# Cross attention: one turn for four heads' maxima, masking on GpSimd, three probability buffers, output products at the end of the chunk

### Which function is being tuned?

```python
def _mha(q, k, v):                      # q (32, 100, 256), k = v = ctx (32, 1444, 256)
    ...
    scores = jnp.einsum('bhqd,bhkd->bhqk', qh, kh) / math.sqrt(hd)
    qi = jnp.arange(Sq)[:, None] + (Sk - Sq)
    ki = jnp.arange(Sk)[None, :]
    causal = ki <= qi
    scores = jnp.where(causal[None, None], scores, jnp.asarray(MASKED_BIAS, scores.dtype))
    attn = jax.nn.softmax(scores, axis=-1)
    out = jnp.einsum('bhqk,bhkd->bhqd', attn, vh)
```

### What does the change do?

The negated maxima of four heads now lie side by side in 12 contraction rows (three parts for each head), one matmul turns them together, and the rows of ones become four blocks that keep for each head its own three rows. The mask matmul of the probabilities is gone: GpSimd sets the masked probabilities of the last tile to zero after the exponential, for four heads in one instruction put between the first and the second step of splitting the next maxima. The mask matmul of the maxima covers 99 columns of the last tile and not 124. There are three buffers of probabilities, one for each chunk. The output products stand at the end of a chunk, two chunks after their scores, and the turns stand between the third and the fourth head's scores; the copy of the output on ScalarE moves from the row's first chunk to its second.

```diff
+    NEG_ROWS = 3 * FOUR
...
     def clear_ones(self, pool):
-        self.nc.gpsimd.memset(self.ones[:, :], 1.0).then_inc(self.cleared, 1)
+        nc, cleared = self.nc, Chain(pool, self.cleared)
+        cleared.begin(self.CONSTANTS - 3)
+        cleared(nc.gpsimd.memset(self.ones[:, :, :], 1.0))
+        cleared(nc.gpsimd.affine_select(out=self.ones[:, :, :], in_=self.ones[:, :, :], compare_op=ALU.is_ge, fill=0.0,
+                                        base=0, pattern=[[-3, FOUR], [0, CHUNK_COLUMNS]], channel_multiplier=1))
+        cleared(nc.gpsimd.affine_select(out=self.ones[:, :, :], in_=self.ones[:, :, :], compare_op=ALU.is_ge, fill=0.0,
+                                        base=2, pattern=[[3, FOUR], [0, CHUNK_COLUMNS]], channel_multiplier=-1))
...
-        probs = mem.sbuf("probs", [LAST, 2, FOUR, FOUR_Q])
+        probs = mem.sbuf("probs", [LAST, SLOTS, FOUR, FOUR_Q])
...
+                def exponentials_done(r, g):
+                    pool.wait_ge(probs_ready, FOUR * (GROUP_CHUNKS * r + CHUNKS * (g + 1)))
+                def mask_probs(r, g):
+                    view = probs[:, CHUNKS - 1, :, HIDES_AT // TILE * SEQ:FOUR_Q]
+                    nc.gpsimd.affine_select(out=view, in_=view, compare_op=ALU.is_ge, fill=0.0, base=REACH,
+                                            pattern=[[0, FOUR], [1, SEQ]], channel_multiplier=-1).then_inc(masked, 1)
-                def split_neg(r, g):
+                def split_neg(r, g, mask_of=None):
+                    if mask_of:
+                        exponentials_done(*mask_of)
...
-                    chain(plain(neg_parts[:, at, 0], neg_max[:, at]))
+                    part = neg_parts[:, g, STACK:ROWS].rearrange("q (h n) -> q n h", n=3)
+                    high = plain(part[:, 0], neg_max[:, at])
+                    if mask_of:
+                        high.then_inc(pool_chain_sem, 1)
+                        mask_probs(*mask_of)
+                        chain.settle()
+                    else:
+                        chain(high)
...
                     if i == 0:
-                        after(act, applied, GROUP_CHUNKS * b + CHUNKS * g + c - 1
-                              if not number(b) or GROUP_CHUNKS * b + CHUNKS * g + c >= 1 else 0)
+                        k = GROUP_CHUNKS * b + CHUNKS * g + c
+                        after(act, applied, max(k - SLOTS + 1, 0) if number(k) else k - SLOTS + 1)
...
-                            if (g, c) == (0, 0) and (not number(b) or b >= 1):
+                            if (g, c) == (0, 1) and (not number(b) or b >= 1):
                                 copy_out(b - 1)
...
-                    for i in range(FOUR):
-                        last = nc.tensor.transpose(bank[NEG_ROW:ROWS, i * SEQ:(i + 1) * SEQ],
-                                                   neg_parts[:, FOUR * g + i, :], ident_bf[0:SEQ, 0:SEQ])
-                    last.then_inc(neg_turned, 1)
+                    nc.tensor.transpose(bank[0:ROWS, 0:SEQ], neg_parts[:, g, :],
+                                        ident_bf[0:SEQ, 0:SEQ]).then_inc(neg_turned, 1)
...
-                            last = nc.tensor.matmul(max_ps[0:SEQ, 2 * pair + i, HIDES_AT:LAST_CHUNK],
-                                                    ident_bf[0:SEQ, 0:SEQ], hides_q[:, :], start=False, stop=True)
+                            last = nc.tensor.matmul(max_ps[0:SEQ, 2 * pair + i, HIDES_AT + REACH + 1:LAST_CHUNK],
+                                                    ident_bf[0:SEQ, 0:SEQ], hides_q[:, REACH + 1:LAST], start=False,
+                                                    stop=True)
...
-                        if t == TILES - 1:
-                            nc.tensor.matmul(target, ident_bf[0:LAST, 0:FULL], hides_bf[:, :], start=True, stop=False)
...
+                    if c == CHUNKS - 1:
+                        pe.wait_ge(masked, GROUPS * r + g + 1)
...
                 def apply_before(b, g, c):
-                    if c:
-                        apply(b, g, c - 1)
+                    if c == CHUNKS - 1:
+                        apply(b, g, 0)
                     elif g:
-                        apply(b, g - 1, CHUNKS - 1)
+                        apply(b, g - 1, c + 1)
                     elif not number(b) or b >= 1:
-                        apply(b - 1, GROUPS - 1, CHUNKS - 1)
+                        apply(b - 1, GROUPS - 1, c + 1)
...
                         for c in range(CHUNKS):
-                            scores_for_probs(b, g, c, 0)
-                            if coming:
-                                scores_for_max(n, ng, c, 0)
-                            scores_for_probs(b, g, c, 1)
+                            for i in range(FOUR):
+                                scores_for_probs(b, g, c, i)
+                                if i < PAIRS and coming:
+                                    scores_for_max(n, ng, c, i)
+                                if i == PAIRS:
+                                    unit(b, g, c)
                             apply_before(b, g, c)
-                            scores_for_probs(b, g, c, 2)
-                            if coming:
-                                scores_for_max(n, ng, c, 1)
-                            scores_for_probs(b, g, c, 3)
-                            unit(b, g, c)
```

More of the change, by code:

```diff
@@ L83, in __call__, with settle @@
         instruction.then_inc(self.sem, 1)
+        self.engine.wait_ge(self.sem, self.origin + self.n)
+    def settle(self):
+        self.n += 1
         self.engine.wait_ge(self.sem, self.origin + self.n)
@@ L174 @@
     PART_RUNS = ((0, 3), (3, 2), (5, 1))
-    CONSTANTS = 9
+    NEG_ROWS = 3 * FOUR
+    CONSTANTS = 10
     def __init__(self, nc, stack, x_tokens, ctx, parts_dram):
@@ L179, in __init__ @@
         self.x_tokens, self.ctx, self.parts_dram = x_tokens, ctx, parts_dram
-        groups, chunks, rows, value = HEADS // FOUR, CHUNKS, self.STACK + 3, HD + 1
+        groups, chunks, rows, value = HEADS // FOUR, CHUNKS, self.STACK + self.NEG_ROWS, HD + 1
         self.keys = [self.sbuf(f"keys{p}", [LAST, TILES, DIM]) for p in range(2)]
@@ L185, in __init__ @@
         self.hides = self.sbuf("hides", [LAST, SEQ])
-        self.hides_bf = self.sbuf("hides_bf", [LAST, SEQ], BF16)
         self.hides_q = self.sbuf("hides_q", [SEQ, LAST], BF16)
@@ L189, in __init__ @@
         self.zeros = self.sbuf("zeros", [128, 1])
-        self.ones = self.sbuf("ones", [rows - self.STACK, FOUR * CHUNK_COLUMNS], BF16)
+        self.ones = self.sbuf("ones", [self.NEG_ROWS, FOUR, CHUNK_COLUMNS], BF16)
         self.cleared = self.sem("cleared")
@@ L203, in clear_small @@
                                         base=reach, pattern=[[1, SEQ]], channel_multiplier=-1))
-        cleared(nc.gpsimd.tensor_scalar(self.hides_bf[:, :], self.hides[:, :], NEG, None, ALU.mult))
         cleared(nc.gpsimd.memset(self.hides_q[:, :], 0.0))
@@ L229, in load @@
         for g in range(HEADS // FOUR):
-            sp.dma_start(self.key_op[g][self.STACK:self.STACK + 3, :, :, :].rearrange("n c h w -> n c (h w)"),
-                         self.ones[:, :].unsqueeze(1).to_broadcast([3, CHUNKS, FOUR * CHUNK_COLUMNS])
-                         ).then_inc(self.ones_in, 16)
+            sp.dma_start(self.key_op[g][self.STACK:self.STACK + self.NEG_ROWS, :, :, :].rearrange("n c h w -> n c (h w)"),
+                         self.ones[:, :, :].rearrange("n h w -> n (h w)").unsqueeze(1)
+                         .to_broadcast([self.NEG_ROWS, CHUNKS, FOUR * CHUNK_COLUMNS])).then_inc(self.ones_in, 16)
         for p in range(2):
@@ L2278, in cross_attention_pass @@
     STACK = len(PARTS_Q) * HD
-    ROWS = STACK + 3
+    NEG_ROWS = 3 * FOUR
+    ROWS = STACK + NEG_ROWS
+    REACH = CTX - SEQ - (TILES - 1) * TILE
+    SLOTS = CHUNKS
     SCALE = float(HD) ** -0.5
@@ L2283, in cross_attention_pass @@
     keys, values, key_op, x_q = opening.keys, opening.values, opening.key_op, opening.x_q
-    hides, hides_bf, hides_q, floor, zeros = opening.hides, opening.hides_bf, opening.hides_q, opening.floor, opening.zeros
+    hides, hides_q, floor, zeros = opening.hides, opening.hides_q, opening.floor, opening.zeros
     keys_in, stacked, x_q_in, ones_in = opening.keys_in, opening.stacked, opening.x_q_in, opening.ones_in
@@ L2360, in cross_attention_pass @@
         neg_rest = mem.sbuf("neg_rest", [SEQ, FOUR])
-        neg_parts = mem.sbuf("neg_parts", [SEQ, HEADS, 3], BF16)
+        neg_parts = mem.sbuf("neg_parts", [SEQ, GROUPS, ROWS], BF16)
         hidden_arg = mem.sbuf("hidden_arg", [SEQ, HEADS])
@@ L2391, in cross_attention_pass @@
         neg_ready, neg_parts_ready = mem.sem("neg_ready"), mem.sem("neg_parts_ready")
-        arg_ready, hidden_ready = mem.sem("arg_ready"), mem.sem("hidden_ready")
+        arg_ready, hidden_ready, masked = mem.sem("arg_ready"), mem.sem("hidden_ready"), mem.sem("masked")
         prob_scores, probs_ready, applied = mem.sem("prob_scores"), mem.sem("probs_ready"), mem.sem("applied")
```

(41 more changed lines are left out.)

### What did one profiled run look like?

The page is one execution under the profiler, slowest core; times in us unless marked ns, Lnnn a source line. Parts: engine busy times, 40 slices in busy tenths (PEclk is TensorE's granted clock), DMA queues, the critical chain, the costliest instruction groups (busy, mean ns, idle before and its releaser), DMA issues. The chain is left out here.

```text
span 3195.9 us, 101882 instructions
## 1 busy us (share of the span) xinstructions
PE 2985.9 (93%) x36269; PEld 2080.8 (65%) x36288; DVE 2279.4 (71%) x3920; ACT 1708.8 (53%) x3314; POOL 1440.4 (45%) x2287
## 2 busy tenths in 40 slices
PE   7999899999989999996999799999999999999898
PEld 5777555555645656565777577777777777776455
DVE  4666699999955555553555688888888888886466
ACT  4555566666611111112555377777777777777443
POOL 3554578778720000002444344454445444443565
PEclk9999899999999999997999799999999999999899
DMA  5000388888850000006000177877777777875010
GB/s 132 1 0 1 97 212 224 219 221 217 219 169 14 14 12 2 9 10 143 3 0 1 43 166 174 179 180 173 175 180 178 173 174 179 180 174 121 32 52 31
DMA packets 207304, 358.20 MB, mean 112 GB/s; under 512 B 36472, under 2 KB 162600, under 8 KB 199500
## 3 DMA queue, kind: packets, MB, share of 16 engines
q1 hardware_dynamic: 205884, 355.48, 45.9%
q10 hardware_dynamic: 1296, 1.12, 0.1%
HBM read 264.72 MB, written 85.07 MB: 109 GB/s over the span
## 5 line engine op out<-in xcount | busy, mean ns | idle before, releaser
L2795 DVE TENSOR_REDUCE cross_part_max<-cross_max_ps 100x2 f32<-100x960 f32 (+1 forms) x768 | 867.6, 1157 | 157.9 <-PE cross_max_ps L2698 91.3
L2608 ACT ACTIVATE cross_probs<-cross_prob_ps 124x400 f32<-124x400 f32 x1536 | 735.8, 504 | 255.4 <-PE cross_prob_ps L2713 227.8
L2713 PE MATMUL cross_prob_ps<-cross_query_op,cross_key_op 99*128 99x100 bf16 x6144 | 545.8, 209 | 6.8 <-ACT cross_probs L2608 1.6
L2713 PEld LDWEIGHTS cross_prob_ps<-cross_query_op,cross_key_op 99*128 99x128 bf16 x6144 | 376.1, 97 | 219.6 <-ACT cross_probs L2608 105.3
L2694 PE MATMUL cross_max_ps<-cross_key_op,cross_query_op 96*100 96x480 bf16 (+1 forms) x1536 | 462.8, 373 | 2.1 <-DVE cross_part_max L2795 2.1
L2729 PE MATMUL cross_out_ps<-cross_probs,cross_values 120*32 120x100 f32 x12288 | 345.1, 252 | 19.8 <-ACT cross_out_t L2615 16.1
L1061 ACT ACTIVATE moe_tanh_g<-moe_gate_ps 128x512 f32<-128x512 f32 (+1 forms) x112 | 61.8, 552 | 464.2 <-PE moe_up_ps L1114 461.3
L2729 PEld LDWEIGHTS cross_out_ps<-cross_probs,cross_values 120*32 120x32 f32 x12288 | 260.6, 110 | 52.9 <-issue 23.0
L776 DVE TENSOR_REDUCE attn_row_max<-attn_score_ps 100x8 f32<-100x800 f32 x128 | 127.1, 993 | 200.5 <-PE attn_score_ps L616 198.6
L1048 POOL TENSOR_TENSOR moe_rstd<-moe_var_eps,shared_minus_half 128x4 f32<-128x4 f32 x7 | 7.1, 1011 | 536.1 <-DVE moe_var_eps L1266 536.1
L2466 POOL TENSOR_TENSOR cross_neg_parts<-cross_neg_max,cross_zeros 100x4 bf16<-100x4 f32 x128 | 26.9, 210 | 480.2 <-DVE cross_neg_max L2807 480.2
(11 more groups left out here) (258 smaller groups left out, 6234.6 us busy)
## 6 DMA issues: line engine op xcount, KB each, us to landing
cross_key_op<-key_parts SPq DMA_DIRECT2D x384, 183.0 KB, 2.8
key_parts<-memory_parts SPq DMA_DIRECT2D x567, 122.0 KB
cross_key_op<-key_parts SPq DMA_DIRECT2D x384, 122.0 KB, 2.8
memory_keys<-in_ctx SPq DMA_DIRECT2D x32, 1320.0 KB
cross_keys<-in_ctx SPq DMA_DIRECT2D x32, 1320.0 KB
cross_key_op<-key_parts SPq DMA_DIRECT2D x384, 61.0 KB, 3.4
memory_keys<-in_ctx SPq DMA_DIRECT2D x32, 124.0 KB
cross_keys<-in_ctx SPq DMA_DIRECT2D x32, 124.0 KB
```

Source lines behind the costliest of these rows:

```text
L2608: nc.scalar.activation(probs[:, (CHUNKS * g + c) % 2, i, :], prob_ps[0:LAST, i % 2, 0:FOUR_Q], ACT.Exp, scale=SCALE).then_inc(probs_ready, 1)
L2713: last = nc.tensor.matmul(target, key_op[g][:, c, i, n * TILE:n * TILE + FULL], query_op[:, FOUR * g + i, :], start=(t < TILES - 1), stop= ...
L2795: nc.vector.tensor_reduce(part_max[:, h:h + 2, c], max_ps[0:SEQ, 2 * pair:2 * pair + 2, 0:chunk_width(c)], AX.X, ALU.max).then_inc(max_tak ...
```

### What were the times without the change?

| what | us |
|---|---|
| median of three runs | 3202.64 |
| the profiled execution, its own time | 3197.57 |
| its span in the profile | 3195.9 |
| TensorE matmuls busy in the span | 2985.9 (93%) |
| VectorE busy | 2279.4 (71%) |
| ScalarE busy | 1708.8 (53%) |
| GpSimd busy | 1440.4 (45%) |
| maxima on VectorE (768 reductions) | 867.6 |
| exponentials on ScalarE (1536) | 735.8 |
| scores for the probabilities on TensorE (6144 matmuls) | 545.8 |
| output products on TensorE (12288 matmuls) | 345.1 |

### What was predicted before the run?

TensorE was taken to bound the cross attention stage; cuts of 1.8 us per row, less what is given back, left net 1.6 to 1.8 us, times 32 rows, say 56 us: 3146 us, range 3118 to 3176.

### Did it help?

New time over old: 0.9766, so faster.

The changed kernel takes 3128.07 us (median of four, 3120.9 to 3129.95) against 3201.59 us for the kernel before: a ratio of 0.9766, 95% interval 0.9753 to 0.978, or 73.5 us less.

A forecast was written before the change was run, and what follows sets the result against it.

The forecast's parts named there:

- TensorE bounds the stage and the other engines have room: Cross attention stage: TensorE matmuls busy 196.55 of 200 us, VectorE 170.65, so work leaving TensorE's queue should shorten it.
- the strongest case for a slower kernel: Cross attention: VectorE falls behind, or each fourth score waits 0.2 us for its bank; near 3222 us, slower at 0.05.
- The mask matmuls at 0.05 us each: TensorE, probabilities: removing 16 mask matmuls, each delaying its successor by 0.05 us, saves 0.8 us per row.
- The turns at 0.043 us each: TensorE, maxima: dropping twelve of 16 turns at a pitch of 0.043 us saves 0.52 us per row.
- The wait for the output copy: TensorE, output products: no 0.52 us wait for the last row's copy; 0.3 us counted, since ScalarE waits for products instead.
- Something is given back at the fourth score: Scores sharing two banks: only one maximum between second and fourth score; 0.1 us lost in some chunks, 0.2 us per row.
- GpSimd's select is quick enough: GpSimd, masked probabilities: select over 400 elements lasts at most 1.1 us, from 271 ns for 100, finishing before its turn.

### Why was the prediction right in its direction and too low in its size?

The forecast was 3146 us, 56 us less; it came to 3128.07 us, 73.5 us less and inside the range of 3118 to 3176. The main cause is that TensorE sets the pace of most of the cross attention stage, and that the time that its queue takes for a row became shorter by 2.51 us for each of the 32 rows (35.58 to 33.07 us from one output copy to the next), where 1.6 to 1.8 us had been counted. Three cuts make up nearly all of it, each measured by a kernel of its own: the new order alone took 30.1 us off the kernel before (3169.82 us), putting the mask matmuls back cost the changed kernel 16.1 us (3144.16 us), and putting four narrow turns back cost it 26.5 us (3154.61 us). That sums to 72.7 us, or 2.42 us per row. Against the forecast the order gave 0.7 us per row more, the turns 0.3 more and the mask matmuls 0.2 less, so the misses cancelled in part.

- **TensorE bounds the stage and the other engines have room.** This held, with a limit. TensorE is busy for 200.00 of 200 us after, VectorE for 181.26, ScalarE for 164.51 and GpSimd for 115.47, and there is almost no wait of TensorE for VectorE's maxima (2.2 us in the whole stage, 2.1 before). The limit is ScalarE: in six of a row's twelve chunks the fourth score waits for its exponential, as told below. So of the strongest case for a slower kernel, VectorE falling behind did not come about, and the wait of every fourth score by 0.2 us came about in half of the chunks, by 0.07 to 0.13 us.
- **The mask matmuls at 0.05 us each, 0.8 us per row.** The pitch was nearly right (0.047 us), but 0.60 us per row came of it. About 0.1 us is missing because in two chunks of a row one of the two added near the fourth score stood where that score would have waited for its exponential anyway.
- **The turns at 0.043 us each, 0.52 us per row.** This step failed, and it is the term that was read wrongly, not only mis-sized: it counted matmuls. Made four times at its full width, the one turn of the changed kernel cost only 0.10 us per row more and nothing that the times show (3127.89 us), since the three more turns fill a wait of the fourth score. What the change took away was mainly two stops around each group of turns. The narrow turns, which write the partitions from 96 on, start 0.27 us after the score ahead of them, and the next score starts 0.27 us after them; for the turns of the queries, four as well but written from partition 0 on, both distances are 0.18 us. That is 0.09 us on entry and 0.09 us on exit, 4 times per row: 0.72 us. Four narrow turns less four wide ones measured 0.81 - 0.10 = 0.71 us per row. Whether the few columns or the first partition makes the stop is open, as both changed together. The Trainium skill, TensorEngine Tiling (Array Packing), section Key Properties, says that changing the tiling mode, as against only the tile, drains TensorE. The trace is in line with that, with 0.09 us on either side, but it does not show the mode of a matmul. The trace of the kernel before had the stops: the turns of the maxima started 0.27 us after the score ahead of them, while those of the queries started after 0.18, and only the pitch inside the four was read. Here are the scores on either side of four turns of the queries, and then the scores on either side of four turns of the maxima, which start at 2104.92:

```profile
2101.42 0.34 PE L2713 MATMUL cross_prob_ps<-cross_query_op,cross_key_op 99*128 99x100 bf16 x4
2101.60 0.34 PE L2652 MATMUL cross_turn_ps<-shared_ident_bf,cross_q_parts 100*96 100x100 bf16 x4
2101.78 0.34 PE L2713 MATMUL cross_prob_ps<-cross_query_op,cross_key_op 99*128 99x100 bf16 x4
...
2104.65 0.34 PE L2713 MATMUL cross_prob_ps<-cross_query_op,cross_key_op 99*128 99x100 bf16 x4
...
2105.19 0.30 PE L2713 MATMUL cross_prob_ps<-cross_query_op,cross_key_op 99*128 99x100 bf16 x3
```

- **The wait for the output copy, 0.52 us, of which 0.3 us was counted, as ScalarE would wait for the products instead.** This step failed too, and it is the largest miss. The discount was wrong: ScalarE shows 0.3 us of idle time ahead of 12 copies together, and TensorE had none ahead of the products. With the new order alone the distances ahead of the products became shorter by 0.56 us per row, those behind them by 0.21 and those at the matmuls for the maxima by about 0.2. The last two were not counted, and the order is worth 1.01 us per row.
- **Something is given back at the fourth score, 0.2 us per row.** The wait is there and is larger. After the single turn the fourth score starts 0.174 us later where 0.045 us would do, 0.13 us in four chunks of each row, and in the two chunks without a turn it starts 0.25 us after the third where 0.18 us would do. That is 0.66 us per row. In those six chunks it starts 0.055 to 0.056 us after the end of the exponential that frees its bank. In the kernel with the new order alone, the four narrow turns filled this time: there the score starts 0.25 us after the exponential. The wait is contained in the three measured parts, so it lowers what the turns and the mask gave, and it is what a next change would have to move.
- **GpSimd's select is quick enough.** It lasts 0.545 us, half of the 1.1 us allowed, and sits between two steps of the split that was there before; no wait of TensorE names it:

```profile
2106.83 0.21 POOL L2480 TENSOR_TENSOR cross_neg_parts<-cross_neg_max,cross_zeros 100x4 bf16<-100x4 f32 x1 [1.33 <-DVE cross_neg_max L2845]
2106.98 0.54 POOL L2528 TENSOR_SCALAR_AFFINE_SELECT cross_probs<-cross_probs 124x400 f32<-124x400 f32 x1
2107.49 0.20 POOL L2549 TENSOR_TENSOR cross_neg_rest<-cross_neg_max,cross_neg_parts 100x4 f32<-100x4 f32 x1
```

### What carries over to other kernels?

Where one engine fills a stage, cost its queue by the distances between starts, before and behind a group of instructions as well as inside it: the stops at the borders of four small matmuls were worth more than the matmuls. A matmul that writes a few partitions in the midst of full ones can be cheaper when it is padded with zeros to the full width: here four turns took 3154.61 us with 12 columns each, written from partition 96 on, and 3127.89 us with 108, written from partition 0 on. And an instruction that is removed just ahead of a wait gives little, as the three more wide turns here, with 0.10 us per row; look first for what the next instruction waits.

### What did the runs show that was not expected?

- Between full matmuls, narrow ones cost 0.09 us on entering and 0.09 us on leaving: 0.27 us from score to turn and from turn to score, where four wide turns have 0.18 and 0.20. As much stands ahead of the output products, which write 32 partitions at a time: the distance from a score to them is 0.277 us, from a score to a full matmul 0.187 us. That the cause is the same there was not tested.
- A TensorE busy for 200.00 of 200 us still had waits in it. The fourth score's 0.13 us does not show as idle time of the matmuls, since the ends of earlier ones cover it; only the distance of starts gives it away (0.174 us behind one turn, and 0.200 us behind four), and the start of the score 0.055 us after the end of its exponential.
- A select over 400 elements on GpSimd took 545 ns where one over 100 took 271 ns: four times the elements in twice the time.
